# Expert stages: down products of two tiles together, their remainders on the two halves of the array's rows, and eight output buffers

### Which function is being tuned?

```python
E, K, F = (32, 4, 176)
...
g = jnp.einsum('ech,ehf->ecf', buf, w_gate)
u = jnp.einsum('ech,ehf->ecf', buf, w_up)
y = jnp.einsum('ecf,efh->ech', jax.nn.silu(g) * u, w_down)
...
out = jnp.zeros((T, Hq), x.dtype).at[tok].add(gath * wv[:, None])
```

### What was edited?

The down products of two tiles are issued together after the up products of every second tile: first the two over 128 rows, then the two remainders, each as a product over 64 rows, one on rows 0 to 63 of the array and one on rows 64 to 127. The zeros in the activations are no longer written. The output buffers are eight instead of four and lie elsewhere in on-chip memory, per layer. VectorE copies the results in pairs. Six semaphores that each layer had for itself (weights, rows of ones) are shared by both, with higher counts; of them one hunk is shown.

```diff
--- before.py
+++ after.py
@@ -63,7 +63,7 @@
 NR = (E, E + 1)
 RING = 4
 ROW_RING = 8
-OUT_RING = 4
+OUT_RING = 8
 LAG = RING - 1
 ROWS_EARLY = ROW_RING + 2 * LAG - 1
 W_FIRST = 4
...
@@ -382,7 +382,8 @@
         acts = (hb[:, :, :].rearrange("p t n -> p (t n)"), QAf)
         KAf = KA[:, :, :].rearrange("p h t -> p (h t)").bitcast(F32)
 
-        erows = X[:, 0:OUT_RING * D].rearrange("p (r n) -> p r n", r=OUT_RING)
+        erows = [t.rearrange("p (r n) -> p r n", r=OUT_RING)
+                 for t in (hb[:, :, :].rearrange("p t n -> p (t n)"), QAf[:, 8192 - OUT_RING * D:8192])]
         rowsT_all = QAf.rearrange("p (k n) -> p k n", k=KD)
         rowsT_ring = X[:, 1024:2048].rearrange("p (r k n) -> p r k n", r=RING, k=KD)
 
...
@@ -474,10 +475,10 @@
 
             def attention_weights(L):
                 sp.dma_start(w_qkv[:, :, :, :], a[f"qkv{L}"].rearrange("a (k p) n -> p a k n", p=P))\
-                  .then_inc(S(f"w_qkv{L}"), 16)
+                  .then_inc(S("w_qkv"), 16)
 
             def output_weights(L):
-                sp.dma_start(w_o[:, :, :], a[f"wo{L}"].rearrange("(k p) n -> p k n", p=P)).then_inc(S(f"w_o{L}"), 16)
+                sp.dma_start(w_o[:, :, :], a[f"wo{L}"].rearrange("(k p) n -> p k n", p=P)).then_inc(S("w_o"), 16)
 
             def row_of(dst, name, sem):
                 n = dst.shape[1]
...
@@ -713,9 +714,6 @@
                     pool.wait_ge(S("zero_rest"), 1)
                 pool.memset(acts[L][HALF:P, f * T:(f + 1) * T], 0.0).then_inc(S("zero_rest"), 1)
                 pool.memset(w_sdn[HALF:P, f, :], 0.0).then_inc(S("zero_rest"), 1)
-                for x in range(2):
-                    no = HALF * (1 - x)
-                    pool.memset(eact[no:no + HALF, x::2, P:2 * P], 0.0).then_inc(S("zero_rest"), 1)
 
                 def rows_in(i):
                     g = NROWT * L + i
...
@@ -732,7 +730,7 @@
                     pool.wait_ge(S("e_sb"), g + 1)
                     pool.indirect_dma_start(
                         out=outs[L], out_offset=bass.IndirectOffsetOnAxis(ap=token[L][:, i:i + 1], axis=0),
-                        in_=erows[:, g % OUT_RING, :], in_offset=None,
+                        in_=erows[L][:, g % OUT_RING, :], in_offset=None,
                         bounds_check=K * T + SPARE * TILES[0] - 1, oob_is_err=False)\
                         .then_inc(S(f"written_{g % OUT_RING}"), 16)
 
...
@@ -1047,7 +1045,7 @@
                     pe.matmul(ps[:, RANKS, 0:4 * TILES[0]], ones_f[0:E, :], seg_of.rearrange("p a n -> p (a n)"),
                               start=True, stop=True).then_inc(S("seg_ps"), 1)
                     list_tokens()
-                    pe.wait_ge(S("zero_rest"), 1 + 4)
+                    pe.wait_ge(S("zero_rest"), 1 + 2)
                     for i in range(NT):
                         shared_down(i)
                 else:
...
@@ -1098,19 +1096,23 @@
                                            start=(k == 0), stop=(k == KD - 1))
                     mm.then_inc(S("e_up"), 1)
 
-                def e_down(i):
-                    g = E0[L] + i
-                    r = g % ROW_RING
-                    pe.wait_ge(S("e_act"), 2 * g + 2)
-                    if g >= 2:
-                        pe.wait_ge(S("e_sb"), g - 1)
-                    if g == 1:
-                        pe.wait_ge(S("places"), 1)
-                    pe.matmul(ps[:, 6 + g % 2, 0:D], eact[:, g % RING, 0:P], w_ex[:, r, KD * UPC * P:EW],
-                              start=True, stop=False)
-                    mm = pe.matmul(ps[:, 6 + g % 2, 0:D], eact[:, g % RING, P:2 * P], w_rest[:, r // 2, :],
-                                   start=False, stop=True)
-                    mm.then_inc(S("e_down"), 1)
+                def e_downs(those):
+
+                    for i in those:
+                        g = E0[L] + i
+                        pe.wait_ge(S("e_act"), 2 * g + 2)
+                        if g >= 2:
+                            pe.wait_ge(S("e_sb"), g - 1)
+                        if g == 1:
+                            pe.wait_ge(S("places"), 1)
+                        pe.matmul(ps[:, 6 + g % 2, 0:D], eact[:, g % RING, 0:P],
+                                  w_ex[:, g % ROW_RING, KD * UPC * P:EW], start=True, stop=False)
+                    for i in those:
+                        g = E0[L] + i
+                        at = HALF * (g % 2)
+                        pe.matmul(ps[:, 6 + g % 2, 0:D], eact[at:at + HALF, g % RING, P:2 * P],
+                                  w_rest[at:at + HALF, g % ROW_RING // 2, :], start=False, stop=True)\
+                          .then_inc(S("e_down"), 1)
 
                 pe.wait_ge(S("dest_done"), L + 1)
                 pe.wait_ge(S(f"s_act{L}"), nsc * NC)
...
@@ -1125,7 +1127,7 @@
 
                 load_place(0)
                 turned_to = 0
-                for i in range(NTILE[L] + LAG):
+                for i in range(NTILE[L] + 2):
                     if i < NTILE[L]:
                         load_place(i + 1)
                         while turned_to <= min(turn_before(i), NROWT - 1):
...
@@ -1136,10 +1138,12 @@
                         e_up(i)
                     if L == 0 and i < 2:
                         (turn_list, spread_list)[i]()
-                    if L == 1 and i == LAG:
+                    if L == 1 and i == 3:
                         pe.wait_ge(S("sh_sb"), NT + TPC)
-                    if i >= LAG:
-                        e_down(i - LAG)
+                    if i >= 3 and i % 2 == 1:
+                        e_downs(range(i - 3, min(i - 1, NTILE[L])))
+                    elif i == NTILE[L] + 1:
+                        e_downs(range(i - 2, NTILE[L]))
                 for i in range(TPC if L == 1 else NT, NT):
                     shared_down(i)
 
...
@@ -1860,13 +1864,16 @@
                     if g >= OUT_RING:
 
                         dve.wait_ge(S(f"written_{g % OUT_RING}"), 16 * uses(g - OUT_RING, OUT_RING))
-                    v.tensor_copy(erows[:, g % OUT_RING, :], ps[:, 6 + g % 2, 0:D]).then_inc(S("e_sb"), 1)
-
-                for i in range(NTILE[L] + LAG):
+                    v.tensor_copy(erows[L][:, g % OUT_RING, :], ps[:, 6 + g % 2, 0:D]).then_inc(S("e_sb"), 1)
+
+                for i in range(NTILE[L] + 2):
                     if i < NTILE[L]:
                         e_mult(i)
-                    if i >= LAG:
-                        e_out(i - LAG)
+                    if i >= 3 and i % 2 == 1:
+                        for x in range(i - 3, min(i - 1, NTILE[L])):
+                            e_out(x)
+                    elif i == NTILE[L] + 1:
+                        e_out(i - 2)
                 gates()
 
                 for n, tiles in enumerate(halves):
```

More of the change, by code:

```diff
@@ L488, in expert_constants @@
                 sp.dma_start(w_rt[:, :, 0:NR[L]], a[f"router{L}"].rearrange("(k p) n -> p k n", p=P))\
-                  .then_inc(S(f"w_router{L}"), 16)
-                sp.dma_start(w_sgu[:, :, 0:n], a[f"sgu{L}"]).then_inc(S(f"w_shared{L}"), 16)
+                  .then_inc(S("w_router"), 16)
+                sp.dma_start(w_sgu[:, :, 0:n], a[f"sgu{L}"]).then_inc(S("w_shared"), 16)
                 sp.dma_start(w_sdn[:, 0:f, :], a[f"sdn{L}"][0:f * P, :].rearrange("(c p) n -> p c n", p=P))\
-                  .then_inc(S(f"w_shared{L}"), 16)
+                  .then_inc(S("w_shared"), 16)
                 sp.dma_start(w_sdn[0:SHARED[L] - f * P, f, :], a[f"sdn{L}"][f * P:SHARED[L], :])\
-                  .then_inc(S(f"w_shared{L}"), 16)
+                  .then_inc(S("w_shared"), 16)
             def zero_outs():
@@ L514, in _ @@
                 for x in range(NSH):
-                    sp.dma_start(KA[KQ + x:KQ + x + 1, :, :], ones[:, :]).then_inc(S(f"k_ones{L}"), 16)
+                    sp.dma_start(KA[KQ + x:KQ + x + 1, :, :], ones[:, :]).then_inc(S("k_ones"), 16)
                 for m in range(KD):
@@ L792, in _ @@
                                 else (S("normed_dve"), DVE_NORMED["attention1"] + TPC)])
-                pe.wait_ge(S(f"w_qkv{L}"), 16)
+                pe.wait_ge(S("w_qkv"), 16 * (L + 1))
                 def qk_product(u, k):
@@ L871, in unit @@
                         pe.wait_ge(*out_of(("yT", c, 1)))
-                        pe.wait_ge(S(f"w_o{L}"), 16)
+                        pe.wait_ge(S("w_o"), 16 * (L + 1))
                         if L == 0:
@@ L896, in unit @@
                         pe.wait_ge(*out_of(("fT", c, 1)))
-                        pe.wait_ge(S(f"w_router{L}"), 16)
+                        pe.wait_ge(S("w_router"), 16 * (L + 1))
                         for i in range(TPC):
@@ L938, in _ @@
                         pe.wait_ge(S(f"qk_sb{L}"), 2 * KD * NC)
-                        pe.wait_ge(S(f"k_ones{L}"), 16 * NSH)
+                        pe.wait_ge(S("k_ones"), 16 * NSH * (L + 1))
                     if x[0] == "score":
@@ L966, in _ @@
                 pe.wait_ge(S(f"exp{L}"), 2 * NSTEP)
```

(4 more changed lines are left out.)

### What did one profiled run look like?

One profiled execution on the slowest core, in us unless ns is written; L12 is line 12 of the kernel. 1 busy time (PEld: TensorE's weight loads), 2 busy tenths in 40 slices (PEclk: granted clock), 3 DMA queues, 4 the chain that ended last, 5 costly groups with the idle time before them and its releaser, 6 DMA issues.

```text
span 826.8 us, 13204 instructions
## 1 busy us (share of the span) xinstructions
PE 678.4 (82%) x4319; PEld 437.2 (53%) x4319; DVE 490.2 (59%) x1354; ACT 313.6 (38%) x660; POOL 248.4 (30%) x288
## 2 busy tenths in 40 slices
PE   3979999995779889999802988999998898988960
PEld 2523433433468768999702533433335448877950
DVE  4489897357733233444477789899265872323457
ACT  3544556762222223222202543465772232313311
POOL 2140102110355655444500182011211006565420
PEclk9999999998789999999955979999999999998995
DMA  2542110600077778999470344020000701676652
GB/s 92 156 131 88 56 33 1 203 28 26 0 228 248 222 229 258 309 289 315 144 245 1 87 133 138 14 97 13 2 1 17 261 1 48 206 227 208 222 204 68
DMA packets 60357, 108.52 MB, mean 131 GB/s; under 512 B 11269, under 2 KB 37211, under 8 KB 60164
## 3 DMA queue, kind: packets, MB, share of 16 engines
q1 hardware_dynamic: 52596, 93.86, 35.3%
q0 software_dynamic: 7632, 13.80, 5.1%
q10 hardware_dynamic: 64, 0.03, 0.0%
HBM read 79.98 MB, written 19.79 MB: 121 GB/s over the span
## 4 chain that ended last, share of the span: by engine, by line
PE 56%; DVE 25%; another core or an unknown queue 5%; issue 4%; ACT 4%; DMA 3%; SPq 1%; POOL 0%; ACTq 0%; POOLq 0%; DVEq 0%
PE ps L1096 13%; DVE mx L1508 10%; PE ps L928 7%; PE ps L914 5%; PE ps L846 5%; PE ps L1109 4%; PE ps L1111 4%; PE ps L960 4%; DVE X L1885 3%; PE ps L1040 2%; PE ps L1072 2%; PE ps L801 2%; PE ps L879 2%; ACT X L1252 2%
## 5 line engine op out<-in xcount | busy, mean ns | idle before, releaser
L1508 DVE TENSOR_REDUCE mx<-ps 128x1 f32<-128x512 f32 (+3 forms) x304 | 180.5, 656 | 25.5 <-PE ps L849 17.1
L1252 ACT ACTIVATE X<-ps 128x1024 f32<-128x1024 f32 (+1 forms) x192 | 146.6, 809 | 89.5 <-PE ps L914 89.0
L733 POOL DMA_INDIRECT outs<-X,token x95 | 94.9, 999 | 109.0 <-DVE X L1863 93.5
L846 PE MATMUL ps<-KA,QA 112*128 112x512 bf16 (+3 forms) x384 | 112.2, 342 | 9.3 <-DVE mx L1508 4.5
L1850 DVE TENSOR_TENSOR X<-ps,X 128x128 f32<-128x128 f32 x95 | 27.7, 292 | 146.8 <-ACT X L1369 96.0
L705 POOL TENSOR_SCALAR_AFFINE_SELECT X<-X 128x512 f32<-128x512 f32 x64 | 40.9, 639 | 220.6 <-ACT X L1252 220.6
L1096 PE MATMUL ps<-QA,KA 128*128 x756 | 99.3, 281 | 3.5 <-issue 3.3
L1096 PEld LDWEIGHTS ps<-QA,KA 128*128 128x128 f32 x756 | 95.3, 197 | 7.5 <-issue 5.6
L914 PE MATMUL ps<-QA,KA 114*128 114x512 bf16 (+3 forms) x384 | 94.0, 330 | 5.6 <-ACT X L1252 4.0
L725 POOL DMA_INDIRECT V<-token_rows,row_of_slot x64 | 65.5, 1023 | 71.7 <-DVE row_of_slot L1774 42.5
L928 PE MATMUL ps<-X,V 128*32 128x512 f32 (+3 forms) x768 | 82.0, 502 | 0.4 <-ACT X L1259 0.4
(11 more groups left out here) (263 smaller groups left out, 871.5 us busy)
## 6 DMA issues: line engine op xcount, KB each, us to landing
KA<-in_ex SPq DMA_DIRECT2D x95, 512.0 KB
X<-in_dn SPq DMA_DIRECT2D x95, 64.0 KB
outs<-empty SPq DMA_DIRECT2D x4, 1024.0 KB, 9.9
X<-outs SPq DMA_DIRECT2D x8, 512.0 KB, 6.2
V<-outs SPq DMA_DIRECT2D x8, 512.0 KB, 7.6
QA<-X SPq DMA_DIRECT2D x28, 128.0 KB, 2.5
KA<-X SPq DMA_DIRECT2D x28, 128.0 KB, 2.6
QA<-w_sdn SPq DMA_DIRECT2D x28, 128.0 KB, 2.5
```

The costliest lines, as they stand in the source:

```text
L733: pool.indirect_dma_start(out=outs[L], out_offset=bass.IndirectOffsetOnAxis(ap=token[L][:, i:i + 1], axis=0), in_=erows[:, g % OUT_RING, : ...
L846: mm = pe.matmul(ps[:, bank, j * w:(j + 1) * w], QA[0:KQ, h, i * P:(i + 1) * P], KA[0:KQ, h, s0:s0 + w], start=True, stop=not diag)
L1252: nc.scalar.activation(probs[:, st % PB, 2 * p:2 * p + 2, off:CH], ps[:, 4 + 2 * p:6 + 2 * p, off:CH], ACT.Exp, scale=SCALE).then_inc(S(f" ...
L1508: v.tensor_reduce(mx[:, part, i, h0:h0 + nh], ps[:, n % RB, 0:nh * w].rearrange("p (h w) -> p h w", h=nh), AX.X, ALU.max)\
```

### How fast was the old version?

| what | value |
|---|---|
| median of 3 runs | 826.59 us (825.83 to 826.63) |
| the profiled execution | 828.51 us, its span 826.8 us |
| TensorE busy | 678.4 us (82%) |
| VectorE, ScalarE, GpSimd busy | 490.2, 313.6, 248.4 us |
| first up product of each expert stage | at 240.2 and 693.4 us |
| last down product of the second stage | begins at 789.0 us |
| scatter of output rows (L733) | 95 times, mean 999 ns on GpSimd |
| gather of token rows (L725) | 64 times, mean 1023 ns on GpSimd |
| silu (L1367) after data from another queue, 240 to 400 us | 8 waits, 29.0 us |
| output copy (L1863) after data from another queue, 240 to 400 us | 2 waits, 1.3 us |
| mean granted TensorE clock | 0.924 |

### What was predicted before the run?

TensorE was taken as the bound later in each expert stage, with a shared bound earlier. Savings of 4.6 us (first stage), 1.6 (second) and perhaps 0.5 (earlier parts) made 6.7 us, 826.6 to 820; range 813.5 to 826.

### Faster or slower?

About level: a run takes 0.48% more time than it did.

The changed kernel takes 830.03 us (826.97 to 833.07, 26 runs) where the kernel before takes 826.61 us in the same series of runs. The ratio is 1.0048, 95% interval 1.0033 to 1.0062: slower by about 4 us. One run of the kernel before took 3008.25 us, which leaves the median where it is. The profiled execution of after took 830.6 us, its span is 828.7 us.

The account below looks back on a forecast made before the run.

Parts of the forecast that it names:

- TensorE is the bound later in each stage, with 2.21 us per tile: Later part of both expert-tile stages: TensorE busy all 20.00 us from 340 to 360 us, 19.73 from 760 to 780.
- One of four 256-column products per pair goes, if the remainders run side by side: Down products of each tile pair: one product, mean 392 ns in the records, is removed if both remainders overlap.
- 0.12 to 0.19 us per tile: Saving per saturated tile, allowing for a second weight-load wait: 4.6 us over about 38 first-stage tiles, 1.6 over 13 second-stage.
- The early parts give perhaps 0.5 us: Earlier parts of both stages: TensorE time returns mostly as waiting; earlier release of weight and output buffers gives perhaps 0.5 us.
- Slower, if weights come in bursts and DMA waits grow, for 829 us: Rival: weight ring refills in bursts, DMA waits of earlier parts grow beyond the array's saving, 829 us; slower had chance 0.07.
- The shared semaphores move nothing; the eight buffers are a part of the 0.5 us: Semaphores shared by both layers change no time; eight output buffers count within the earlier parts' perhaps 0.5 us.
- The DMA engines limit the first stage's gain: First saturated part: DMA already busy for 0.92, so it shortens by at most about 8%, 6.5 us of 85.

### Why was the prediction wrong?

The forecast was 820 us, faster by 6.7 us; measured were 830.0 us, slower by 4 us. Both parts of the sum failed, the saving where TensorE is the bound and the small gain in the early parts, for different reasons.

The main cause of the slowdown is the order in pairs in the early part of the expert stages, and there mostly TensorE's clock. With pairs in the early part alone and all products over 128 rows, the kernel took 831.84 us against 827.03 for the kernel before, ratio 1.0054 (1.0029 to 1.0078). With pairs only in the rest of the stages the ratio was 0.9992 (0.9968 to 1.0016). TensorE comes to stops in the early part whatever the order: for some microseconds its products come singly, with idle time between them. From the first up product of the first stage to tile 28 its idle time is 12.4 us with the pairs there, before it is 12.8 us, but the time for which it works at the low level, 1.2 GHz, is 22.4 us instead of 10.0, and this part takes 96.9 us instead of 91.3. In the changed kernel itself it takes 95.2 us, with 14.9 us at the low level and 14.7 us of idle time: about 2.5 of the 3.9 us more are the clock, by half of the difference at the low level, and 1.9 us idle time. This holds for the first stage; in the early part of the second one the traces with and without pairs overlap, in time and in clock.

Point by point:

- **TensorE is the bound later in each stage, with 2.21 us per tile.** Right. It is busy without a break from 340 to 360 us before, and for 19.73 of 20 us in the second stage, and what a pair costs there can be read product by product.
- **One of four 256-column products per pair goes, if the remainders run side by side.** The overlap is right: two 64-row remainders take 0.63 us, and one alone, in the kernel with halves but one tile at a time, takes 0.63 us as well. The 392 ns that I took for one product is the mean of one record; a product leaves two (190 records for 95 tiles), which overlap, and takes 0.43 us in the chain of waits.
- **0.12 to 0.19 us per tile.** This term was mis-sized; the trace gives under 0.02 us: 4.37 us per pair where twice 2.20 is 4.40. What was missing is the price of going over from 128-row to 64-row products, 0.20 us, and back, 0.19 to 0.20 us, each once in every pair. With a change at every tile and nothing side by side the kernel took 841.71 us, ratio 1.0205, and a saturated tile 2.59 us. I took the wait for the second weight load for the only cost; of the 0.39 us that I had for a product that left it 0.01 to 0.15 us per pair. The example that I leaned on, products on separate columns with 82.0 us busy for 768 records of 502 ns, shows that they overlap, and I took from it that the overlap is free; what going over to them and back costs I hadn't read. (Records overlap on the full array too: 190 of 392 ns are 74.5 us, and the group is busy for 59.2.) Where the halves were used only with TensorE saturated, they made 0.6 us of difference, which isn't distinguishable from none.
- **The early parts give perhaps 0.5 us.** This is the step with the wrong sign. I had looked at waits there, and took TensorE's time to be free because it wasn't the only bound. The row that I quoted, 17.94 us busy in 20 at a clock of 0.95, held the warning: a stretch with stops in it is here also one in which the granted clock falls, and in these kernels the order of the products changed how much work was then done at the low level. Within the intervals that is the whole slowdown: the order in pairs with all products over 128 rows has the ratio 1.0044 (1.0018 to 1.0069), the whole change 1.0048.
- **Slower, if weights come in bursts and DMA waits grow, for 829 us.** The time was nearly hit, but that is luck, as the mechanism is another one. Up to tile 28 the idle time of TensorE grew by 1.9 us in the changed kernel and not at all in the kernel with early pairs, which is the slower one, and the DMA share in 250 to 330 us is lower with early pairs, 0.69 against 0.75.
- **The shared semaphores move nothing; the eight buffers are a part of the 0.5 us.** The two alone, in the order of before, have the ratio 1.0008 (0.9983 to 1.0033), so nothing is seen of either; a gain of 0.5 us would be too small to see.
- **The DMA engines limit the first stage's gain.** Never tested, since there was no gain to limit. The sum was slightly off: 8% of 85 us is 6.8 us, not 6.5.

What stays open is why such stops are followed by more work at the low clock when the products come in pairs. In the trace of the changed kernel, one stop falls among the 24 up products in a row, of which some then come singly, with 0.34 to 1.06 us between them:

```profile
291.09 0.36 PE L1094 MATMUL ps<-QA,KA 128*128 x1 [0.46 <-issue]
292.51 0.37 PE L1094 MATMUL ps<-QA,KA 128*128 x1 [1.06 <-issue]
293.22 0.37 PE L1094 MATMUL ps<-QA,KA 128*128 x1 [0.34 <-issue]
...
295.94 2.76 PE L1094 MATMUL ps<-QA,KA 128*128 x12
```

The last row is a whole tile at the low clock: 12 up products in 2.76 us, where they take 1.50 at the full clock. That a stop in a longer run of short products leaves TensorE with less to do than one that takes in a down product would fit, but it is only argued. Nor is it shown what the stops are: nearly all products that come late in them wait for no semaphore that the trace shows. In the first stage of the kernel before the last gather starts at 315 us and the last stop ends at 321 us.

### What carries over to other kernels?

Price a change between full-height and half-height products before using the array's halves: here it was 0.39 us for the way there and back, against 0.43 us that one product beside another saves. By this account side-by-side products pay when many of them stand between two such changes; with more than two it wasn't tried. And where TensorE has stops, read the granted clock of the stretch beside the busy time: an order that changes nothing in a saturated stretch cost 4 to 5 us of 827 here through one with stops, while the busy and idle time in 80 us of it stayed within 0.5 us of what they were.

### What did the runs show of the hardware?

- One 64-row product of 256 columns (f32, two records) takes 0.63 us between two groups of 128-row products, and so do two on different halves; over 128 rows one takes 0.43 us. Going back costs 0.19 us on the first products behind it (12 in 1.53 us instead of 1.34).
- A slower order can have the higher clock and the fewer stops. With halves one tile at a time the mean granted clock over five runs is 0.935 (0.928 before), and the idle time of TensorE up to tile 28 is 8.1 us instead of 12.8 us: of the 0.39 us per tile almost nothing is seen there (91.8 us against 91.3), and in the 34 tiles after all of it (88.2 us against 74.9).
- In one execution each, the granted clock fell at three of six stops of the first stage in the kernel before and at all five with early pairs, and the longest single idle time in these stops is 2.3 us.
